# Graph and mixer network: edge masks stored by the first graph stage, loaded by the last; edge sums split within a turn

### What does this kernel compute?

```python
# layer 0: weighted sum over the edges into each node
support = xn @ weight
x += segment_sum(support[src] * edge_weight[:, None], dst) + bias
# layer 1: attention over the edges (a self loop for each node is added)
xp = (xn @ W).reshape(n, 4, 64)
alpha = leaky_relu(a_src[src] + a_dst[dst], 0.2)
ex = exp(alpha - segment_max(alpha, dst)[dst])
w = ex / segment_sum(ex, dst)[dst]
x += elu(segment_sum(xp[src] * w[..., None], dst) + bias)
```

### What was edited?

1. The first stage builds its masks in f32 (`b_mask` is f32 now) and SP stores each group to a new DRAM tensor `g.masks` (49 x 128 x 2304 f32). `build(q)` also waits until the store from its buffer has ended.
2. The projection stage casts `g.e_dst` to bf16, turns it on PE (7 transposes), copies it and stores it as `g.rel` (49 x 2304 bf16), all edges of a tile in one row.
3. The last stage loads both, one tile ahead of its use: the masks straight into `e_spread` (three buffers now, f32), the row of `g.rel` for all 128 partitions into `e_rel`. Gone are L1997, `expand`, and `st0` to `st2` on PE and ACT. `pick` reads the upper 16 bits of each f32 of `e_spread` as bf16. The turned masks come from a new part on DVE, `turn_masks@0`, between `finish` and `scan`: `e_rel` against the partition's number.
4. `e_messages` has four buffers.
5. `sums` is split: `sums0@1` where it was, `sums1@1` after `outputs@3` and ahead of `turn_mixed@0`.

```diff
-DVE_ORDER = ("build@0 exponents@1 finish@2 scan@0 norm@3 tangent@1 scale@1 last_of_run@0 gate_1@3 sum_up@2 gate_2@3 "
+DVE_ORDER = ("build@0 exponents@1 finish@2 turn_masks@0 scan@0 norm@3 tangent@1 scale@1 last_of_run@0 gate_1@3 sum_up@2 gate_2@3 "
...
-ACT_ORDER = ("expand@1 rows@0 exps@1 st0@0 elu@2 xf_turned@3 st1@0 scale@0 square4@1 tanh@2 layer_1@3 st2@0 gates@3 picks@0 relu@-1 "
+ACT_ORDER = ("rows@0 exps@1 elu@2 xf_turned@3 scale@0 square4@1 tanh@2 layer_1@3 gates@3 picks@0 relu@-1 "
...
-PE_ORDER = ("scores@0 residual@1 turn_run@0 st0@0 turned@3 st1@0 layer_1@3 st2@0 pick@0 sums@1 layer_2@3 "
-            "lift0@-1 fetch@0 turn_weighed@3 outputs@3 turn_mixed@0 lift1@-1")
+PE_ORDER = ("scores@0 residual@1 turn_run@0 turned@3 layer_1@3 pick@0 sums0@1 layer_2@3 "
+            "lift0@-1 fetch@0 turn_weighed@3 outputs@3 sums1@1 turn_mixed@0 lift1@-1")
...
-        mask = sb("b_mask", [P, MSK, HALF, P], BF16)
+        mask = sb("b_mask", [P, MSK, HALF, P])
...
+            def store_mask(q):
+                sp.wait_ge(s["mask_ready"], q + 1)
+                sp.dma_start(g.masks[q // 2, :, q % 2 * HALF * P:(q % 2 + 1) * HALF * P], mask[:, q % MSK, :, :].rearrange("p j n -> p (j n)")).then_inc(mask_out[q % MSK], 16)
...
+                    dve.wait_ge(mask_out[q % MSK], 16 * (q // MSK))
...
+            sp.wait_ge(s["rel_ready"], 1)
+            sp.dma_start(g.rel.rearrange("(m k) (j n) -> (k j) m n", k=GROUP, n=P), rel[:, :, :]).then_inc(s["rel_out"], 16)
...
+            def masks(t):
+                if t >= 3:
+                    sp.wait_ge(s["agg_done"], t - 2)
+                sp.dma_start(spread[:, t % 3, :, :].rearrange("p j n -> p (j n)"), g.masks[t, :, :]).then_inc(masks_in[t % 3], 16)
+
+            def nodes_of_edges(t):
+                if t >= 2:
+                    sp.wait_ge(s["spreadt_ready"], t - 1)
+                sp.dma_start(rel[:, t % 2, :], row(g.rel[t, :])).then_inc(rel_in[t % 2], 16)
             conv_rows(0)
-            turns({"x2_rows": x2_rows, "own_rows": own_rows, "conv_rows": conv_rows, "store": store}, "conv_rows@-2 own_rows@-1 x2_rows@1 store@3")
+            turns({"x2_rows": x2_rows, "own_rows": own_rows, "conv_rows": conv_rows, "masks": masks, "nodes_of_edges": nodes_of_edges, "store": store},
+                  "conv_rows@-2 nodes_of_edges@-1 own_rows@-1 x2_rows@1 masks@-1 store@3")
...
-                if t >= 3:
-                    pool.wait_ge(s["agg_done"], t - 2)
+                if t >= 4:
+                    pool.wait_ge(s["agg_done"], t - 3)
...
+            def turn_masks(t):
+                dve.wait_ge(s["fetched_done"], t)
+                dve.wait_ge(rel_in[t % 2], uses(t, 2))
+                dve.tensor_scalar(spread_t[:, :, :].rearrange("p j n -> p (j n)"), rel[:, t % 2, :], mine[:, 0:1], None, ALU.is_equal).then_inc(s["spreadt_ready"], 1)
...
             def pick(t):
-                pe.wait_ge(s["spread_ready"], t + 1)
+                pe.wait_ge(masks_in[t % 3], uses(t, 3))
                 pe.wait_ge(s["runh_ready"], t + 1)
                 for j in range(STEPS):
-                    last = pe.matmul(row_ps[:, j * 13:(j + 1) * 13], spread_h[:, t % 2, j, :], run_h[:, j, :], start=True, stop=True)
+                    upper = spread[:, t % 3, j, :].bitcast(BF16).rearrange("p (n two) -> p n two", two=2)[:, :, 1]
+                    last = pe.matmul(row_ps[:, j * 13:(j + 1) * 13], upper, run_h[:, j, :], start=True, stop=True)
...
-            def sums(t):
-                pe.wait_ge(s["agg_ready"], t)
-                pe.wait_ge(s["expanded"], t + 1)
-                for half in range(2):
+            def sums(half):
+                def part(t):
+                    pe.wait_ge(s["agg_ready"], t)
                     pe.wait_ge(s["scaled"], t * 2 + half + 1)
                     for j in range(half * HALF, half * HALF + HALF):
-                        last = pe.matmul(agg_ps[:, 0:D + 4], spread[:, j, :], messages[:, t % 3, j, 0:D + 4], start=j == 0, stop=j == STEPS - 1)
-                last.then_inc(s["agg_done"], 1)
+                        last = pe.matmul(agg_ps[:, 0:D + 4], spread[:, t % 3, j, :], messages[:, t % 4, j, 0:D + 4], start=j == 0, stop=j == STEPS - 1)
+                    if half:
+                        last.then_inc(s["agg_done"], 1)
+                return part
```

More of the change, by code:

```diff
@@ L672, in layer0_graph_and_attention @@
         x_loaded = [sem("b_x_in" + str(b)) for b in range(3)]
+        mask_out = [sem("b_mask_out" + str(b)) for b in range(MSK)]
         xn_loaded, base_out, base_loaded = ([sem("b_" + n + str(b)) for b in range(2)] for n in ("xn_in", "base_out", "base_in"))
@@ L744, in _ @@
                         load_xn(i + 1)
+                while stored < GROUPS and HALF * stored - BUILD_LEAD < max(end, 1):
+                    store_mask(stored)
+                    stored += 1
                 for t in tiles_done(begin, end):
@@ L749, in _ @@
                         load_x(t + 3)
+            for b in range(MSK):
+                sp.wait_ge(mask_out[b], 16 * sum(q % MSK == b for q in range(GROUPS)))
         @block.gpsimd
@@ L1476, in _ @@
         def _(act):
+            act.wait_ge(s["rel_turned"], 1)
+            act.copy(rel[:, :, :], rel_ps[0:GW, 0:GROUP * P].rearrange("p (m n) -> p m n", m=GROUP)).then_inc(s["rel_ready"], 1)
             def logs(n):
@@ L1667, in step @@
                 last.then_inc(s["projected"], 1)
+            pe.wait_ge(s["dsth_ready"], 1)
+            for m in range(GROUP):
+                last = pe.transpose(rel_ps[0:GW, m * P:(m + 1) * P], dst_h[:, m * GW:(m + 1) * GW], ident_h[:, :])
+            last.then_inc(s["rel_turned"], 1)
             turn(0, 0)
@@ L1857, in _ @@
         def _(act):
-            def expand(t):
-                act.wait_ge(s["agg_done"], t)
-                act.wait_ge(s["spread_ready"], t + 1)
-                act.copy(spread[:, :, :], spread_h[:, t % 2, :, :]).then_inc(s["expanded"], 1)
             def rows_(t):
@@ L1974, in _ @@
             act.wait_ge(s["bn_ready"], 1)
-            turns({"expand": expand, "rows": rows_, "st0": spread_turned(0), "st1": spread_turned(1), "st2": spread_turned(2), "picks": picks, "fetches": fetches,
+            turns({"rows": rows_, "picks": picks, "fetches": fetches,
                    "exps": exps, "elu": elu, "relu": relu, "copies0": copies(0), "copies1": copies(1), "square2": square2, "scale": scale, "square3": square3, "mixed_turned": mixed_turned,
@@ L2183, in _ @@
             dve.sem_inc(s["bn_ready"], 1)
-            turns({"build": build, "scan": scan, "last_of_run": last_of_run, "node_max": node_max, "exponents": exponents, "scale": scale, "finish": finish,
+            turns({"build": build, "turn_masks": turn_masks, "scan": scan, "last_of_run": last_of_run, "node_max": node_max, "exponents": exponents, "scale": scale, "finish": finish,
                    "tangent": tangent, "sum_up": sum_up, "norm": norm, "attend": attend, "gate_1": gate_1, "gate_2": gate_2, "gate_3": gate_3,
@@ L2194, in scores @@
                 pe.transpose(row_ps[0:S4, P:2 * P], first[:, :, :].rearrange("p j h -> p (j h)"), g.ident[:, :]).then_inc(s["turned_rows"], 1)
-            def turn_spread(r):
-                def part(t):
-                    pe.wait_ge(s["spread_ready"], t + 1)
-                    pe.wait_ge(s["st_copied"], t * 3 + r)
-                    for j in range(6):
-                        last = pe.transpose(st_ps[:, j * P:(j + 1) * P], spread_h[:, t % 2, r * 6 + j, :], ident_h[:, :])
-                    last.then_inc(s["st_done"], 1)
-                return part
             def turn_run(t):
@@ L2310, in _ @@
             pe.wait_ge(s["weights"], LOADS)
-            turns({"scores": scores, "st0": turn_spread(0), "st1": turn_spread(1), "st2": turn_spread(2), "turn_run": turn_run, "pick": pick, "fetch": fetch,
-                   "sums": sums, "lift0": lift(0), "lift1": lift(1), "turn_mixed": turn_mixed, "residual": residual, "turned": turned, "layer_1": layer_1, "layer_2": layer_2,
+            turns({"scores": scores, "turn_run": turn_run, "pick": pick, "fetch": fetch,
+                   "sums0": sums(0), "sums1": sums(1), "lift0": lift(0), "lift1": lift(1), "turn_mixed": turn_mixed, "residual": residual, "turned": turned, "layer_1": layer_1, "layer_2": layer_2,
                    "turn_weighed": turn_weighed, "outputs": outputs}, PE_ORDER)
```

57 lines of the change are left out of this document (29 added, 28 removed).

### Where does the old version spend its time?

One profiled execution on the slowest core, in us unless ns is written; L12 is line 12 of the kernel. 1 busy time (PEld: TensorE's weight loads), 2 busy tenths in 40 slices (PEclk: granted clock), 3 DMA queues, 4 the chain that ended last, 5 costly groups with the idle time before them and its releaser, 6 DMA issues. The chain is left out here.

```text
span 4163.0 us, 59961 instructions
## 1 busy us (share of the span) xinstructions
PE 3220.3 (77%) x18623; PEld 2776.9 (67%) x18623; DVE 2484.4 (60%) x6587; ACT 1763.6 (42%) x4710; POOL 2298.2 (55%) x2269
## 2 busy tenths in 40 slices
PE   0269978989889768999568457878778887887887
PEld 0147767878777667888467446666666676666775
DVE  6445445666656552000474367777777777777775
ACT  0035534434444232333123255555555555555553
POOL 2167777777777402222450276666666666666660
PEclk9989989999999959999789778787787778778777
DMA  4163344444444315667454433333333333333330
GB/s 138 43 188 100 107 119 131 128 125 129 128 130 133 82 62 189 235 232 228 124 164 131 138 98 94 94 94 94 95 94 95 95 92 92 94 94 93 93 88 12
DMA packets 320772, 488.35 MB, mean 117 GB/s; under 512 B 55600, under 2 KB 242187, under 8 KB 320459
## 3 DMA queue, kind: packets, MB, share of 16 engines
q0 software_dynamic: 94752, 264.28, 22.8%
q1 hardware_dynamic: 225707, 220.27, 16.6%
HBM read 398.73 MB, written 85.63 MB: 116 GB/s over the span
## 5 line engine op out<-in xcount | busy, mean ns | idle before, releaser
L1831 POOL DMA_INDIRECT e_messages<-att_table,e_src x882 | 1044.7, 1184 | 293.0 <-issue 292.7
L764 POOL DMA_INDIRECT b_messages<-sup_table,e_src x882 | 888.9, 1008 | 275.2 <-issue 268.4
L965 PE MATMUL b_agg<-b_messages,b_spread 128*128 128x256 f32 x1764 | 432.4, 395 | 82.6 <-DMA b_messages<-sup_table,e_src 82.5
L965 PEld LDWEIGHTS b_agg<-b_messages,b_spread 128*128 128x128 f32 x1764 | 335.4, 198 | 134.2 <-issue 88.0
L2230 PE MATMUL e_aggps<-e_messages,e_spread 128*128 128x260 f32 x1764 | 403.2, 388 | 0.0
L2230 PEld LDWEIGHTS e_aggps<-e_messages,e_spread 128*128 128x128 f32 x1764 | 334.4, 192 | 50.0
L1333 POOL DMA_INDIRECT d_rows<-xe_table,slot_token x112 | 105.8, 945 | 409.1 <-PE d_turn L1373 259.3
L775 ACT ACTIVATE b_spread<-b_mask,e_weight 128x128 f32<-128x128 bf16 x882 | 267.4, 392 | 124.4 <-PE b_agg L965 122.6
L1362 DVE TENSOR_TENSOR d_y<-d_down,d_w 128x512 f32<-128x512 f32 x56 | 38.8, 692 | 387.0 <-PE d_down L1394 387.0
L2061 DVE TENSOR_TENSOR e_messages<-e_messages 128x2304 f32<-128x2304 f32 x98 | 247.8, 2567 | 0.0
L1394 PE MATMUL d_down<-d_w,d_hidden 128*128 128x256 f32 x896 | 202.5, 379 | 0.0
(11 more groups left out here) (442 smaller groups left out, 7475.2 us busy)
## 6 DMA issues: line engine op xcount, KB each, us to landing
d_w<-L_ffn_down SPq DMA_DIRECT2D x56, 640.0 KB, 5.0
d_w<-L_ffn_up SPq DMA_DIRECT2D x56, 514.0 KB, 3.9
conv<-c_conv SPq DMA_DIRECT2D x49, 384.0 KB, 2.9
e_conv<-conv SPq DMA_DIRECT2D x49, 384.0 KB, 3.6
y_table<-d_y SPq DMA_DIRECT2D x56, 256.0 KB, 2.1
b_messages<-sup_table,e_src POOLq DMA_INDIRECT x882, 2.8
e_messages<-att_table,e_src POOLq DMA_INDIRECT x882
att_table<-c_table SPq DMA_DIRECT2D x49, 134.0 KB, 2.0
```

What stands on the lines that cost most here:

```text
L764: pool.indirect_dma_start(messages[:, q % MSG, j, :], None, g.sup_table[:, :], bass.IndirectOffsetOnAxis(ap=g.e_src[:, e:e + 1], axis=0)). ...
L965: last = pe.matmul(agg_ps[t % 2][:, 0:D], spread[:, q % SPR, c % HALF, :], messages[:, q % MSG, c % HALF, :], start=j == 0, stop=j == STEP ...
L1831: pool.indirect_dma_start(messages[:, t % 3, j, :], None, g.att_table[:, :], bass.IndirectOffsetOnAxis(ap=g.e_src[:, t * STEPS + j:t * STE ...
```

### How fast was the old version?

| what | value |
|---|---|
| time, median of 2 runs | 4164.52 us (4163.47 to 4165.58) |
| the profiled execution, time | 4164.72 us |
| its span, first to last instruction | 4163.0 us, 59961 instructions |
| PE matmul / weight load busy | 3220.3 us (77%) / 2776.9 us (67%) |
| DVE busy | 2484.4 us (60%) |
| ACT busy | 1763.6 us (42%) |
| POOL busy | 2298.2 us (55%) |
| mean granted TensorE clock | 0.864 |
| HBM read / written | 398.73 / 85.63 MB |

### What did the forecast say?

The last stage was taken as bound by a loop through several engines, 35.3 us a turn. (1.3 + 0.95) x 46 turns = 103.5 us less, 3 more: 4164.5 - 103.5 + 3 = 4064 us, range 4035 to 4130.

### What happened to the run time?

The kernel now needs 1.6% less time.

The changed kernel takes 4098.4 us (4095.5 to 4101.2, 2 runs) where the kernel before takes 4164.5: a ratio of 0.984, 95% interval 0.983 to 0.986. That is within the range and 34 us above the forecast of 4064. The profiled execution has a span of 4093.8 us against 4163.0, 69.2 less. L2136 is the new number of `attend`'s first line (L2108 before), L2131 of `norm`, L2178 of `weigh`, L2250 of the sums, L2260 and L2262 of `lift`.

What follows compares the result with a forecast made beforehand.

Steps and rivals of the forecast that it cites:

- What bounds the kernel: Last stage: no engine is full, a loop through several engines binds it, at 35.3 us a turn; POOL paces the first stage.
- DVE's masks, ScalarE's copies, PE's transposes at nothing: Last stage: removing the mask build, `expand` with its three copies, and 18 transposes a turn each gains 0 on the path.
- `weigh`'s wait, 1.3 a turn: Between `norm` and `weigh`: moving half the sums behind `outputs` ends DVE's wait for PE, gaining 1.3 us a turn.
- N to `weigh`: From the start of `norm` (N) to `weigh`; the prediction read 17.6 us as lasting to the next `attend`.
- `lift1` at full clock, 0.95 a turn: Root chain between `attend` and `norm`: the moved sums fill PE's hole, the clock stays up, gaining 0.95 us a turn.
- Rival 2: Clock falls before the moved sums, so `lift1` ends late: 4250 us, or near 4160 if it rises halfway; chance 0.09.
- A+11.4: A is the start of `attend`; the slower case was to decide from `lift1` ending 1.3 us later than A+10.1.
- Rival 1: Between `attend` and `norm`, `lift1` stays at half clock and only `weigh`'s wait goes: 4108 us; chance 0.20.
- Rival 3: Between `norm` and `weigh`, the clock rises only inside the sums and PE is late for `weigh`: 4168 us; chance 0.05.
- Rival 4: Before `norm`, `turn_masks` keeps POOL off its root operations, 0.35 us a turn: 4080 us, 4122 at most; chance 0.06.
- Rival 5: First stage: the mask stores stretch it by up to 80 us, giving 4144 us; chance 0.04.
- Buffers, loads, POOL's pace: Last stage: four message buffers and two more loads cost 0 (loads up to 1 us a turn); POOL's loop, 31.1, fits.

Runs made afterwards that it cites:

- the run with the filled hole: Stored masks and whole sums, with 13 idle products on PE between `outputs` and `turn_mixed`: 4115.5 us, ratio 0.988 against the kernel before.
- the sums ahead: The changed kernel with the second half of the sums ahead of `turn_weighed` and `outputs`, not behind them: 4069.5 us.
- 13 and 5: The changed kernel with the sums cut 13 steps early and 5 late, not 9 and 9: 4068.7 us, ratio 0.977 against the kernel before.
- the runs with `copies0` first: The changed kernel with sums cut 13 early, 5 late and ScalarE's `copies0` ahead of `square3`: 4034.1 us; the same with idle products in three PE gaps: 4027.4.
- The two kernels with whole sums: The changed kernel with `sums1` put back directly behind `sums0`: 4157.0 us; the same with 13 idle products between `outputs` and `turn_mixed`: 4115.5 us.

### Why was the prediction right and where it was not?

- *What bounds the kernel*: right. The last stage is a loop, and its 45 regular turns gave 70.6 us, more than the whole 69.2.
- *DVE's masks, ScalarE's copies, PE's transposes at nothing*: wrong with the split, where they are worth 17 us, and nearly right without it (7). The prediction looked for what DVE and ScalarE gain and did not ask what DVE's mask build does to POOL, though it noted that gathers are slow beside DVE's long work. With the split the square ends a microsecond earlier wherever the clock holds, POOL's root operations become the next late thing, and in the kernel that still builds masks on DVE they come late. `turn_masks` was expected at 1.65 us and takes 0.81, the lower bound; it ends 0.4 us before the roots begin in the good turn (2788.00 and 2788.43) and 1.6 in the bad one, so nothing hangs on it there; at 1.65 it would have reached into the roots' time.
- *`weigh`'s wait, 1.3 a turn*: right in kind. N to `weigh` fell by 1.54 with the split alone and by 1.62 in all; the wait over the whole stage was 1.39, and 1.3 was read from the middle of it. (The 17.6 us that the prediction calls N to the next A are N to `weigh`; N to the next A is 18.4 in that turn. Its sums use the 17.6 as N to `weigh`.)
- *`lift1` at full clock, 0.95 a turn*: the size is right, 0.97 in the run with the filled hole. `lift1` is at clock 1.00 in all 46 turns of the changed kernel.
- *The step that failed* is "The stretch ahead of the hole ... has the same work in both kernels, and the clock stayed at 1.00 through it and through `attend`; so I take the full gain." It has the same work but not the same gaps. The prediction removed DVE's wait for PE and did not ask who waits next: PE, which now reaches `turn_weighed` 1 us before its operand. That is the term 0.95 x 46 = 44: in its place stands (16.57 - 16.69) x 46 = -6, half of it from the one start-up turn (22.4 against 19.3). With 1.62 x 46 = 75 for 60, the turns give 69 where 103.5 were forecast. That the time still lies in the range is partly luck: the range was laid around the forecast and rivals 1 and 4, and the time comes from turns of the forecast mixed with turns of rival 2.
- *Rival 2, which named this* ("PE has short holes before and within `outputs`"), is what 20 of 46 turns do, in its halfway form: the clock rises inside the sums, they take 6.20 and not 8.14, and `lift1` ends at A+11.4, 1.3 later than in the kernel before: the very point from which, by the prediction, the change gives nothing. Such a turn lasts 34.8, against 35.24 for the regular turn of before. It had 0.09 as a rival for all turns. It should have been a share of turns, with a price: a part of the turns in each state, and the mean between 4064 and 4160.
- *Rival 1* fell for the change, but lives in two experiments: with the sums ahead, and with 13 and 5, 21 and 12 turns have `lift1` slow. *Rival 3* fell: `weigh` never waits for PE. *Rival 4* fell for the change: POOL's L1877 starts within 0.1 us of the end of ScalarE's square in both turns, and `turn_masks` is over by then. But its mechanism is real, at 0.81 us and not 1.65. The Trainium skill (SBUF — State Buffer, "Who interferes with whom") has DVE's two-port modes and POOL exclude each other for a whole instruction; the runs with `copies0` first fit that, where L1877 met `turn_masks` and ended 0.1 us behind its end, whenever it had begun; in which mode `turn_masks` ran, no row names. *Rival 5* fell: the first stage's last edge sum starts at 1429.6, before at 1430.8.
- *Buffers, loads, POOL's pace*: right; the gathers' mean fell from 1184 to 1101 ns. What the first three turns lose, 6.3 us, was not foreseen; it comes with the stored masks.

The Trainium skill (TensorE: Matmul & The Clock Gate, Part 1) has matmul activity lift the half clock and idleness bring it back. The two kernels with whole sums agree: `lift1` at 0.50 behind an empty hole, and three transposes in 0.52 us at 1.00 behind one filled with idle products. What the forecast left unpriced is that the rule works against the change in another place as well, ahead of `outputs`.

### What carries over to other kernels?

When a wait between two engines goes, write down the other one's idle time at the same spot before booking anything else: here PE's new 1.5 us of idleness ahead of `outputs` lay off the path and still cost 2.2 us in 20 turns, since the 5 us of work behind it ran mostly at half clock. Where a gain rests on the clock staying up, look for gaps ahead of the work, not only for the one that is being filled, and price it as a share of turns. Look at the turns one by one: a mean of 16.69 that hardly moved was 18 turns at 15.5 and 21 at 17.6. And read the clock in each turn before naming it as the cause: the split alone has more long turns than the whole change, but half of its turns are long at full clock. Where one half of a change takes the limit away, price the other half again: the masks gave 7 us without the split and 17 with it.

### What was not expected of the hardware?

- The same two gaps of 0.99 and 0.47 us (longer in a few turns), with equal busy times around them, end at a clock of 1.00 in 19 turns and of 0.50 in 26. Which it will be is not settled by anything in these rows, and stays open. The Trainium skill (TensorE: Matmul & The Clock Gate, Part 1) has the activity monitor run on its own time and not in step with the kernel's instructions; that would fit, and no run here shows it.
- Work that nobody needs made the kernel faster by 50 us of 4098, once the gaps were closed; too much of it (5.97 us in a hole of 3.2) ate its whole gain.
- A gather that is running when DVE's mask build L1997 ends has taken up to 3.27 us where others take 0.95, and ends 3.37 us after the build's start, whether it began 0.1 or 1.2 us into it: 30 such gathers in the kernel before and 47 with the split alone, all within 0.01 us. It is held until the build is over. With the stored masks there is no such instruction, and the gathers' mean is 1101 ns and not 1184.
- A product of two 128x128 f32 tiles is two records of 0.115 us each, where I had written one into the expectation (13 products are 26 records and 3.06 us); a transpose of that size is one record.
- `turn_masks` on 16-bit values does 2304 columns in 0.81 us, where a cast from int32 to f32 took 0.561 for 782: half the time a column.
